# Who adds the two stored partial rows of the last token tile: GpSimd, or TensorE behind its one-hot products

### Which function is being tuned?

```python
logits = xf @ gate_w.T
w, idx = jax.lax.top_k(logits, TOP_K)          # TOP_K = 2
w = jax.nn.softmax(w, axis=-1)
combine = zeros((T, 32)).at[arange(T)[:, None], idx].add(w)
...
def body(acc, params):
    W, b, c = params
    return (acc + c[:, None] * (xf @ W.T + b), None)
out, _ = jax.lax.scan(body, zeros_like(xf), (expert_w, expert_b, combine.T))
x = x + out
```

### What was edited?

TensorE multiplies the two partial rows of token tile 7 by the identity, in float32, into the PSUM bank that already holds the tile's one-hot products. GpSimd adds those of tiles 3 to 6 only, and VectorE adds tile 7's bank alone.

```diff
-ON_VECTOR = 3
+ON_VECTOR, ON_TENSOR = 3, NT - 1
...
-            for j in range(ON_VECTOR, NT):
+            for j in range(ON_VECTOR, ON_TENSOR):
                 pool.wait_ge(part_in[j], 16)
                 nc.gpsimd.tensor_tensor(part(j)[:, 0], part(j)[:, 0], part(j)[:, 1], ALU.add).then_inc(parts_added, 1)
...
-            for j in range(ON_VECTOR, NT):
+            for j in range(ON_VECTOR, ON_TENSOR):
                 add_both_parts(j)
+                add_hot(j)
+            for j in range(ON_TENSOR, NT):
                 add_hot(j)
...
                     v = mm(hot_bank(j)[:], hot[i][:].rearrange("p h l -> p (h l)")[:, P * j:P * (j + 1)], hot_rows(i, half),
-                           start=(i == 0 and half == 0), stop=(i == HOT - 1 and half == 1))
-                if i == HOT - 1:
+                           start=(i == 0 and half == 0), stop=(i == HOT - 1 and half == 1 and j < ON_TENSOR))
+                if i == HOT - 1 and j < ON_TENSOR:
                     v.then_inc(hot_mm, 1)
+
+            def add_loaded(j):
+
+                pe.wait_ge(part_in[j], 16)
+                for k in range(2):
+                    v = mm(hot_bank(j)[:], ident, part(j)[:, k], start=False, stop=(k == 1))
+                v.then_inc(hot_mm, 1)
...
             for j in range(NT):
                 for i in range(HOT - 1 if j < 4 else 0, HOT):
                     add_up(i, j)
+                if j >= ON_TENSOR:
+                    add_loaded(j)
```

### What does the profiler show before the change?

One profiled execution on the slowest core, in us unless ns is written; L12 is line 12 of the kernel. 1 busy time (PEld: TensorE's weight loads), 2 busy tenths in 40 slices (PEclk: granted clock), 3 DMA queues, 4 the chain that ended last, 5 costly groups with the idle time before them and its releaser, 6 DMA issues.

```text
span 271.3 us, 4859 instructions
## 1 busy us (share of the span) xinstructions
PE 259.2 (96%) x1715; PEld 156.1 (58%) x1715; DVE 140.0 (52%) x389; ACT 83.9 (31%) x146; POOL 97.9 (36%) x101
## 2 busy tenths in 40 slices
PE   7889999999999999999999999999999999999990
PEld 3468666786786787878877774333334333333670
DVE  3483747665635673377822454323663412361696
ACT  1277457661322214465612122212121212113200
POOL 0797980000300000001730554457735352221482
PEclk9999999999999999999999999999999999999996
DMA  7946566999306467629399999147999999994994
GB/s 263 403 176 240 181 204 185 306 349 295 119 1 247 142 196 207 179 83 349 121 374 412 388 394 400 66 130 239 390 403 421 418 419 413 423 384 143 387 372 163
DMA packets 24824, 74.50 MB, mean 275 GB/s; under 512 B 5707, under 2 KB 7531, under 8 KB 20448
## 3 DMA queue, kind: packets, MB, share of 16 engines
q1 hardware_dynamic: 19888, 63.83, 63.9%
q0 software_dynamic: 3472, 7.81, 7.8%
q10 hardware_dynamic: 1440, 2.56, 2.5%
HBM read 63.23 MB, written 17.66 MB: 298 GB/s over the span
## 4 chain that ended last, share of the span: by engine, by line
PE 72%; DMA 9%; DVE 8%; issue 4%; POOL 3%; ACT 2%; SPq 2%; DVEq 0%
PE bank L1768 27%; PE bank L1652 8%; PE bank L1818 7%; PE bank L1566 6%; PE bank L1637 5%; PE bank L1741 4%; DMA yg<-y_tab,recs 3%; POOL slots L794 3%; PE bank L1917 3%; DMA slots<-kept,sid 2%; DVE acc L1433 2%; DMA base<-in_base 2%; DMA y_tab<-yv 2%; PE bank L1672 2%; PE bank L1458 2%
## 5 line engine op out<-in xcount | busy, mean ns | idle before, releaser
L1768 PE MATMUL bank<-wbuf,xT 128*32 128x512 f32 (+1 forms) x432 | 74.2, 598 | 0.1
L1818 PE MATMUL bank<-md,hid 128*128 128x512 f32 x176 | 50.1, 418 | 0.0
L1768 PEld LDWEIGHTS bank<-wbuf,xT 128*32 128x32 f32 (+1 forms) x432 | 20.0, 122 | 37.7 <-issue 36.7
L794 POOL DMA_INDIRECT slots<-kept,sid x16 | 16.4, 1023 | 64.2 <-DVE sid L1194 60.9
L1230 DVE COPY xT<-bank 128x512 f32<-128x512 f32 x20 | 13.8, 691 | 45.0 <-PE bank L1741 44.9
L1818 PEld LDWEIGHTS bank<-md,hid 128*128 128x128 f32 x176 | 31.2, 189 | 8.7 <-issue 3.7
L1020 ACT ACTIVATE res<-bank,recs 128x512 f32<-128x512 f32 x20 | 13.7, 687 | 69.4 <-PE bank L1768 69.4
L1652 PE MATMUL bank<-by_pair,ty 128*128 128x512 f32 x128 | 32.1, 395 | 0.0
L809 POOL DMA_INDIRECT r_tab<-res,recs x17 | 17.2, 1011 | 29.8 <-ACT res L1020 28.0
L801 POOL DMA_INDIRECT yg<-y_tab,recs x20 | 20.4, 1019 | 20.9 <-DMA y_tab<-yv 12.8
L1652 PEld LDWEIGHTS bank<-by_pair,ty 128*128 128x128 f32 x128 | 23.5, 188 | 5.4 <-issue 0.6
(11 more groups left out here) (210 smaller groups left out, 323.9 us busy)
## 6 DMA issues: line engine op xcount, KB each, us to landing
wbuf<-in_w SPq DMA_DIRECT2D x32, 1024.0 KB, 12.3
by_pair<-y_tab SPq DMA_DIRECT2D x64, 128.0 KB, 2.8
y_tab<-plain SPq DMA_DIRECT2D x16, 256.0 KB, 3.0
r_tab<-in_zero SPq DMA_DIRECT2D x1, 4096.0 KB, 24.2
wbuf<-r_tab SPq DMA_DIRECT2D x8, 512.0 KB, 8.0
acc<-in_x SPq DMA_DIRECT2D x1, 2048.0 KB, 9.2
y_tab<-yv SPq DMA_DIRECT2D x8, 256.0 KB, 3.9
out<-acc ACTq DMA_DIRECT2D x8, 256.0 KB, 3.5
```

What stands on the lines that cost most here:

```text
L794: pool.indirect_dma_start(out=slots, out_offset=bass.IndirectOffsetOnAxis(ap=sid[:, j, k:k + 1], axis=0), in_=rec[:, j, k], in_offset=None ...
L1768: v = mm(RS[t % 2][p0:p0 + w], xT[x_slot(t)][:, c, p0:p0 + w], wbuf[buffer(r)][:, c], start=(c == 0), stop=(c == DC - 1))
L1818: v = mm(DN[j % 2][:], hid[:, t, part, c], md[:, c], start=(c == 0 and part == 0), stop=(c == HC - 1 and part == 1))
```

### How fast was the old version?

| | |
|---|---|
| time, median of 3 runs (lowest to highest) | 273.99 us (273.07 to 275.03) |
| profiled execution, its own time | 273.1 us |
| its span in the trace | 271.3 us |
| busy PE, DVE, ACT, POOL | 259.2, 140.0, 83.9, 97.9 us |
| last addition of VectorE begins | 268.09 us |

### What happened to the run time?

| | before | after |
|---|---|---|
| time, median of 20 runs | 274.07 us | 272.93 us |
| profiled execution, its own time | 273.1 us | 272.41 us |
| its span in the trace | 271.3 us | 270.6 us |
| from VectorE's first addition of a bank to the end of its last | 10.28 us | 9.11 us |
| from VectorE's addition of tile 3's bank to the end of its last | 7.08 us | 6.02 us |

What follows compares the result with a forecast made beforehand. The prediction took VectorE's unbroken chain of additions behind the last expert tile to set the end: 0.7 + 0.35 = 1.05 us off, 0.3 us back for the stores, net 0.75 us, so 273.2 us (272.2 to 274.3 us).

Steps and rivals of the forecast that it cites:

- One addition off VectorE's chain: VectorE's chain behind the last expert tile: without the addition of tile 7's partial rows, 0.7 us less, issue included.
- GpSimd done earlier: End of kernel: GpSimd done near 264.6, not 266.19 us, so VectorE's addition of tile 6's rows shrinks by 0.35 us.
- TensorE's two float32 products stay hidden: TensorE after its one-hot products: both products end near 266.5 us, VectorE reaches tile 7 near 267.0 us, some 0.5 us margin.
- 0.3 us given back: Last two stores: issued some 0.7 us apart where it was 1.3 us, estimated to cost 0.3 us of the gain.
- The strongest way to the other side: TensorE's float32 products, late or longer through later loads: ending at 268.6 us or later, nothing is won, time 274.3 us.

### Why was the prediction right?

The measured change is -1.12 us (-0.60 to -1.62 us), within 1% and faster, and 272.93 us lies 0.3 us from the 273.2 us forecast (range 272.2 to 274.3 us). The main cause is the one addition that VectorE no longer makes for the last token tile. VectorE's chain of additions ended the kernel. With an equal addition put back on it, the stretch from VectorE's addition of token tile 3's PSUM bank to VectorE's end grew from 6.02 to 6.74 us, where it had been 7.08 us in the kernel before; and the time was that of before (1.0004 of it, 0.9977 to 1.0031).

- *One addition off VectorE's chain, 0.7 us.* In the traces it is 0.72 us, both between the traces of before and after (2.01 against 1.29 us from tile 6's bank to the end) and by putting the addition back.
- *GpSimd done earlier, so VectorE's addition of tile 6's rows takes 0.69 and not 1.03 us: 0.35 us.* Between the two traces this is 1.03 against 0.68 us, as forecast. With a fifth addition put back on GpSimd it took 0.81 us, 0.13 us more. That addition read the same rows twice, and it ended 0.89 us after the addition of VectorE's that it had waited for, where the real one ended 1.12 us after; the estimate for a full one is 1.02 us, close to the 1.03 us of before. So 0.13 us is shown by an edit, and the rest of the 0.35 us is worked out from rows. Without any addition by GpSimd at the end all four of VectorE's took 0.68 to 0.69 us. The page "SBUF — State Buffer" of the Trainium skill (section "Who interferes with whom") says that a VectorE instruction with two SBUF inputs contends with a GpSimd instruction that reads SBUF; section "SBUF: two separate sides" adds that whoever starts first holds the shared ports for the whole instruction and the other is blocked. The traces agree with the first: VectorE's additions of a PSUM bank kept their 0.69 us beside GpSimd. They agree with the second but for about 0.13 us: VectorE's additions of two SBUF operands, 0.68 us long alone, ended 0.54 to 0.56 us after GpSimd's did.
- *TensorE's two float32 products stay hidden, by 0.5 us.* They were hidden, by 0.88 us: they took 1.88 us together (forecast 2.18 us, from products that ran one at a time; here the four records began 0.43 us after one another), and the last addition began at 267.32 us, behind their end at 266.44 us. With both left out the same stretch was 6.00 us against 6.02 us. The margin is real and small: with a second tile's products on TensorE the last addition waited 2.42 us for it, and the kernel took 1.0002 times the time of before (0.9977 to 1.0027).
- *0.3 us given back, because the last two stores come closer together.* This term was sized too large, and the forecast came out 0.37 us short of the measured gain. From VectorE's end to the end of the span it was 2.5 us before (271.3 - 268.78) and 2.6 us after (270.6 - 268.01). The transfers of the two stores say more: each lasts 0.82 us where it is alone. Before, the last one began 0.5 us after the one ahead of it had ended; after, the two ran on without a pause, in 1.52 us together. The last one ended 1.70 us after VectorE's end in the kernel before and 1.79 us after it in the changed kernel. So being close cost the stores 0.09 us. By the traces the net gain is 1.06 - 0.09 = 0.97 us and not 0.75 us; the remaining 0.15 us to the measured 1.12 us is inside its interval, as 0.75 us is too. So the time alone doesn't show this term to be wrong.
- *The strongest way to the other side, TensorE's products late because of the loads,* didn't come about: TensorE began on them at 264.56 us, directly behind its one-hot products. It was not far off: in three of the five edited kernels that keep the products TensorE waited 0.20 to 0.41 us for the load of tile 7's rows. The point put to it, nothing won from products that end at 268.6 us on, was too late by the prediction's own rows: VectorE's last addition began at 268.09 us before, so nothing would have been won on the chain from there on.

What stays open is how the timed gain divides. The times with single parts put back have intervals of about 0.7 us to each side, and only the traces, one for each kernel, tell the parts apart.

### What carries over to other kernels?

Where the kernel's end is one engine's chain of equal steps, price a change at that chain: one step of 0.7 us gone is 0.7 us off the chain's end, as long as the engine that takes the work over stays ahead. Compute that margin first and stop when it is used up; here it was 0.88 us, and a second tile's products (1.88 us) gave all of the gain back. For effects of 1 us, compare stretches behind a common instruction and not spans: the work ahead of this one moved by up to 1.7 us between profiles. And where an operation is put back as a stand-in, give it operands like the real one's: the stand-in that read one set of rows twice ended 0.2 us earlier than the real addition, and hid most of a term of 0.35 us.

### What did the runs show of the hardware?

GpSimd's and VectorE's additions of two SBUF operands take turns in both directions. GpSimd's took 1.28 to 1.30 us alone and up to 1.75 us where one of VectorE's was under way as it began; it then ended 1.12 to 1.16 us after VectorE's (0.89 to 0.90 us where it read the same rows twice). In the kernel after, VectorE's addition of tile 4's rows ends at 263.66 us (262.60 + 1.06), and GpSimd's last one, from 263.07 us on, ends at 264.81 us, 1.15 us later. So GpSimd's help isn't free: VectorE's period of one token tile is 1.70 us beside it (262.60 to 264.30 us) and 1.32 us with GpSimd silent (261.97 to 263.29 us), 0.38 us of each tile spent on turns.

Two stores of 256 KB that come close together cost each other little. These are stretches around the last two stores (us, busy times by engine, then PEclk, DMA share, GB/s), three of the kernel before and one of the kernel after:

```profile
268.34:269.16 0.82, 0.00 (x0) 0.00 (x0) 0.44 (x1) 0.00 (x0) 0.00 (x0) 0.50 0.84 317
269.16:269.66 0.50, 0.00 (x0) 0.00 (x0) 0.00 (x0) 0.00 (x0) 0.00 (x0) 0.50 0.01 4
269.66:270.49 0.83, 0.00 (x0) 0.00 (x0) 0.00 (x0) 0.00 (x0) 0.00 (x0) 0.50 0.83 313
...
268.28:269.80 1.52, 0.00 (x0) 0.00 (x0) 0.00 (x0) 0.00 (x0) 0.00 (x0) 0.73 0.93 345
```

Before, each store moves its bytes in 0.82 us, at 313 to 317 GB/s, with a pause between them. After, both are done in 1.52 us without a pause, at 345 GB/s. The last transfer ended 1.70 us after VectorE's end where it was alone (the kernel before, and three of the edited ones) and 1.79 to 1.80 us after it with another close ahead (the kernel after, and the ones with GpSimd's addition put back and with the products left out). The tail behind VectorE's end still varies by more than that: with GpSimd's addition put back it was 2.8 us, with the last transfer done after 1.80 us of it as elsewhere.

The granted clock at the end didn't matter to the tail. It went from 1.0 to 0.5 of full speed (2.4 to 1.2 GHz) between 267 and 268 us in the kernel before, where TensorE had ended at 264.32 us, and at 269 us in the kernel after, where TensorE had ended at 266.44 us; with both tiles on TensorE it stayed at 1.0 to the end. The tails behind VectorE's last end were 2.5, 2.6 and 2.5 us.
